# Three schedule changes in a two-stage transformer block on one core: the place of the copies of x, the bank of the right sides, the place of the solver's steps

**Trace summary.** One profiled execution on the slowest core, in us unless ns is written; L12 is line 12 of the kernel. 1 busy time (PEld: TensorE's weight loads), 2 busy tenths in 40 slices (PEclk: granted clock), 3 DMA queues, 4 the chain that ended last, 5 costly groups with the idle time before them and its releaser, 6 DMA issues. The chain is left out here.

```text
span 1849.6 us, 34895 instructions
## 1 busy us (share of the span) xinstructions
PE 1670.2 (90%) x11116; PEld 1611.8 (87%) x11116; DVE 1402.6 (76%) x4553; ACT 831.7 (45%) x1584; POOL 429.4 (23%) x534
## 2 busy tenths in 40 slices
PE   1799999999999999898599898999999999999997
PEld 1698888988888888897499898989999999999997
DVE  2778888888888888886577778786867767777773
ACT  3566666766667665664132222223233333333332
POOL 2433444333443334433100101010101001101100
PEclk9899999999999999999699999999999999999999
DMA  4212122212122211210100101010101101111110
GB/s 120 86 53 59 53 61 64 70 55 56 50 70 64 55 55 49 64 51 28 62 27 27 62 27 52 26 55 26 52 29 52 52 26 52 52 35 43 52 35 20
DMA packets 73292, 93.77 MB, mean 51 GB/s; under 512 B 31823, under 2 KB 51345, under 8 KB 73201
## 3 DMA queue, kind: packets, MB, share of 16 engines
q1 hardware_dynamic: 71616, 91.05, 16.4%
q10 hardware_dynamic: 1584, 1.77, 0.3%
HBM read 53.41 MB, written 39.39 MB: 50 GB/s over the span
## 5 line engine op out<-in xcount | busy, mean ns | idle before, releaser
L409 PE MATMUL bank<-w,b_hid 128*128 128x284 f32 x2304 | 353.8, 309 | 37.5 <-DVE b_hid L1681 36.6
L409 PEld LDWEIGHTS bank<-w,b_hid 128*128 128x128 f32 x2304 | 327.3, 198 | 48.5 <-DVE b_hid L1681 46.0
L409 PE MATMUL bank<-b_xt,w 128*128 128x384 f32 x1536 | 317.8, 342 | 0.0
L409 PEld LDWEIGHTS bank<-b_xt,w 128*128 128x128 f32 x1536 | 268.3, 189 | 0.0
L1604 ACT ACTIVATE b_hid<-bank 128x384 fp32r<-128x384 f32 x256 | 126.0, 492 | 259.9 <-PE bank L1539 259.9
L1638 POOL TENSOR_TENSOR b_yy<-b_yl,bz 128x272 f32<-128x272 f32 x32 | 23.4, 731 | 746.7 <-DMA b_yl<-y_spill 746.7
L1681 DVE SCALAR_TENSOR_TENSOR b_hid<-bank,b_hid 128x384 fp32r<-128x384 f32 x256 | 137.0, 552 | 17.0 <-ACT b_hid L1604 16.3
L879 POOL TENSOR_TENSOR a_h<-a_h,a_ln_g 128x256 f32<-128x256 f32 x64 | 45.4, 731 | 362.4 <-ACT a_h L797 362.4
L660 PE MATMUL bank<-a_ew,a_ek 128*128 128x256 f32 x512 | 119.5, 387 | 4.1 <-ACT a_ek L783 4.0
L905 POOL TENSOR_TENSOR a_ks<-a_kw,a_ks 128x400 fp32r<-128x400 f32 x64 | 102.9, 1609 | 81.5 <-ACT a_ks L832 81.5
L1059 DVE TENSOR_SCALAR a_ck<-bank,a_ln 128x384 f32<-128x384 f32 (+1 forms) x128 | 80.2, 626 | 54.7 <-PE bank L730 50.9
(11 more groups left out here) (221 smaller groups left out, 4064.5 us busy)
## 6 DMA issues: line engine op xcount, KB each, us to landing
a_x<-in_x SPq DMA_DIRECT2D x64, 256.0 KB, 4.5
h_spill<-a_h SPq DMA_DIRECT2D x32, 384.0 KB, 2.4
pq_spill<-a_pq SPq DMA_DIRECT2D x32, 384.0 KB, 2.6
b_pq<-pq_spill SPq DMA_DIRECT2D x32, 384.0 KB, 3.4
b_h<-h_spill SPq DMA_DIRECT2D x32, 384.0 KB, 3.8
out<-b_out SPq DMA_DIRECT2D x32, 384.0 KB, 2.5
a_h<-in_txt SPq DMA_DIRECT2D x32, 128.0 KB, 2.0
a_pk<-in_w SPq DMA_DIRECT2D x1, 568.0 KB, 3.6
```

The costliest lines, as they stand in the source:

```text
L409: mm = pe.matmul(out, a, b, start=start and n == 0, stop=stop and n == len(passes) - 1)
```

**Old kernel.**

- time, median of 3 runs: 1847.57 us (1843.33 to 1848.13)
- time of the profiled execution: 1851.28 us
- its span: 1849.6 us
- mean granted TensorE clock: 0.969
- TensorE busy, matmuls: 1670.2 us (90%), x11116
- VectorE busy: 1402.6 us (76%)
- ScalarE busy: 831.7 us (45%)
- GpSimd busy: 429.4 us (23%)

**Task.**

```python
q, k, v = proj(Wq), proj(Wk), proj(Wv)              # of x: 64 channels, 4 heads, 256 tokens
y = sigmoid(q) * (exp(wb) @ (exp(k) * v)) / (exp(wb) @ exp(k))
h = layernorm(y @ out_w + out_b + x) * g + b
h = concatenate([h, txt], axis=1)                   # 384 tokens x 256
n = layernorm(h)
Q, K, V = heads(n @ Wq.T + bq), heads(n @ Wk.T + bk), heads(n @ Wv.T + bv)   # 16 heads of 16
C_Q, C_K = sq_dists(Q, landmarks(K)), sq_dists(K, landmarks(K))
Phi_Q, Phi_K = exp(-C_Q / t), exp(-C_K / t)
Y = solve(W_kernel, Phi_K.T @ [V, 1])               # one small system per sample and head
h = h + (Phi_Q @ Y)[:, :-1] / (Phi_Q @ Y)[:, -1:] @ Wo.T + bo
h = h + mole(relu(mole(layernorm(h), W1, A1, B1, R1)), W2, A2, B2, R2)
```

**Change tried.** In the first stage all skews but that of the copies of x grow by one. ScalarE's two copies of x move from the middle to the end of its turn; the second now reads the first's result, XS, and not x with a stride of four elements, and the load of x no longer waits for it. The banks are given by hand: they stay as the ring had them, but z, the right sides, goes from bank 0 to bank 5, that of the denominators. In the second stage the solver no longer takes a step behind each low half of hid (8 a turn) and ahead of each step of the inverse deviation (18 a turn), but one ahead of every fourth of those (4 a turn), 11 behind the last low half of hid and 4 behind the low half of xt. That is 19 a turn, so that groups 1 to 3 end later, and their stores move to turns 8, 15 and 23.

```diff
-        order = ([("kv", 0, 1), ("kv", 1, 1), ("q", 0, 1), ("den", 0, 1), ("num", 0, 1)]
-                 + [("cq", i, 4) for i in range(CH)] + [("t", i, 4) for i in range(NT * TB)]
-                 + [("xt", 0, 3), ("xt", 1, 3)] + [("z", i, 4) for i in range(ZB)]
-                 + [("ak", 0, 3), ("ak", 1, 3), ("aq", 0, 3), ("aq", 1, 3), ("h", 0, 1)]
-                 + [("v", i, 3) for i in range(NT)] + [("ck", i, 3) for i in range(CH)])
+        order = ([("kv", 0, 2), ("kv", 1, 2), ("q", 0, 2), ("den", 0, 2), ("num", 0, 2)]
+                 + [("cq", i, 5) for i in range(CH)] + [("t", i, 5) for i in range(NT * TB)]
+                 + [("xt", 0, 4), ("xt", 1, 4)] + [("z", i, 5) for i in range(ZB)]
+                 + [("ak", 0, 4), ("ak", 1, 4), ("aq", 0, 4), ("aq", 1, 4), ("h", 0, 2)]
+                 + [("v", i, 4) for i in range(NT)] + [("ck", i, 4) for i in range(CH)])
...
-        ring = Ring(order, free, t.banks, own={"den": (5,), "num": (6,), "h": (7,)}, shared=range(5))
+        own = {"den": (5,), "num": (6,), "h": (7,)}
+        if solver:
+            own |= {"kv": (0, 1), "q": (2,), "cq": (3, 4), "t": (0, 1, 2), "xt": (3, 4), "z": (5,),
+                    "ak": (1, 2), "aq": (3, 4), "v": (0, 1, 2), "ck": (3, 4)}
+        ring = Ring(order, free, t.banks, own=own, shared=range(5))
...
             def load_x(x):
                 if x.follows(2):
                     sy.wait_ge(xs_low.sem, xs_low.upto(x, back=2))
-                if x.follows(2):
-                    sy.wait_ge(xo_made.sem, xo_made.upto(x, back=2))
...
-                act.activation(XO[0:C, x.par, :, :], X[0:C, x.par, :, :].rearrange("p l h -> p h l"), ACT.Copy)\
-                    .then_inc(xo_made.sem, 1)
+                act.wait_ge(xs_high.sem, xs_high.upto(x))
+                act.activation(XO[0:C, x.par, :, :], XS[0:C, x.par, :, :], ACT.Copy).then_inc(xo_made.sem, 1)
...
-                pipeline(act, [(1, exp_k), (1, exp_q), (3, norm2), (4, kernels_k), (0, split_x), (2, norm1),
-                               (3, take_xt), (4, kernels_q), (3, take("ak")), (3, take("aq")), (0, high_weights)],
-                         peel=6)
+                pipeline(act, [(2, exp_k), (2, exp_q), (4, norm2), (5, kernels_k), (3, norm1), (4, take_xt),
+                               (5, kernels_q), (4, take("ak")), (4, take("aq")), (0, split_x), (0, high_weights)],
+                         peel=8)
...
-                    weave = solver and x.s + (2 if part == 2 else 1) >= 16
-                    inverse_deviation(ve, x, ST, RS, rs_made, part, weave and solver.every_other(ve, 0))
+                    weave = solver and x.s + (3 if part == 2 else 2) >= 17
+                    inverse_deviation(ve, x, ST, RS, rs_made, part, weave and solver.every(2, ve, 0))
...
+            pipeline(ve, [(2, v_exp_k(0)), (2, v_exp_k(1)), (3, stats(2), 1)] + after + [
+                (2, denominator), (5, clamp("cq")), (5, take_turned), (4, low_xt), (2, inverse(0)),
+                (2, inverse(1)), (2, y), (1, low_x), (2, stats_before, 1), (4, low("ak")), (5, right_sides),
+                (4, low("aq")), (4, take_v(0)), (4, take_v(1)), (4, take_v(2)),
+                (2, stats(0), 1), (2, stats(1), 1)] + at_once + ([(0, solve_rest, 4)] if solver else []),
+                     peel=8, unrolled=bool(solver))
...
-    def every_other(self, ve, *groups):
-        return lambda n: n % 2 and next(self.run(ve, *groups), None)
+    def every(self, period, ve, *groups):
+        return lambda n: n % period == period - 1 and next(self.run(ve, *groups), None)
+
+    def advance(self, steps, ve, *groups):
+        for _ in range(steps):
+            next(self.run(ve, *groups), None)
...
-                if x.s in (6, 11, 16):
-                    solver.store(sy, (1, 2, 3)[(x.s - 6) // 5])
-                if x.s == 6:
+                if x.s in (8, 15, 23):
+                    solver.store(sy, {8: 1, 15: 2, 23: 3}[x.s])
+                if x.s == 8:
                     solver.load(sy, 3)
...
-                                      solver and (lambda n: next(solver.run(ve, 1, 2, 3), None)))
...
+                                      solver and solver.every(4, ve, 1, 2, 3))
...
-            extra = [(0, solve)] if solver else []
-            hid = [[(2, low_hid(i))] + extra for i in range(FC)]
-            pipeline(ve, [(1, low_ot)] + hid[0] + hid[1] + [(3, low_zt(1))] + hid[2]
-                     + [(3, finish), (1, residual(0))] + hid[3] + hid[4] + [(1, residual(1)), (1, residual(2))]
-                     + hid[5] + hid[6] + hid[7] + [(1, low_xt), (0, divide(0)), (0, divide(1)), (0, divide(2)),
-                                                   (1, shift(0)), (1, gate(0)), (2, shift(1)), (1, low_zt(0)),
-                                                   (2, gate(1))], peel=6, unrolled=bool(solver))
+            beside = [[(0, solve(n))] if solver else [] for n in (11, 4)]
+            pipeline(ve, [(1, low_ot), (2, low_hid(0)), (2, low_hid(1)), (3, low_zt(1)), (2, low_hid(2)),
+                          (3, finish), (1, residual(0)), (2, low_hid(3)), (2, low_hid(4)), (1, residual(1)),
+                          (1, residual(2)), (2, low_hid(5)), (2, low_hid(6)), (2, low_hid(7))] + beside[0]
+                     + [(1, low_xt)] + beside[1] + [(0, divide(0)), (0, divide(1)), (0, divide(2)), (1, shift(0)),
+                                                    (1, gate(0)), (2, shift(1)), (1, low_zt(0)), (2, gate(1))],
+                     peel=6, unrolled=bool(solver))
```

More of the change, by code:

```diff
@@ L600, in load_group @@
             def load_group(x):
-                for g, when in ((0, 14), (1, 22), (2, 33)):
+                for g, when in ((0, 15), (1, 23), (2, 34)):
                     if x.s == when:
@@ L610, in _ @@
             if solver:
-                pipeline(sy, [(2, load_txt), (6, store_z), (0, load_x), (0, load_weights), (3, store_h), (5, store_w),
-                              (5, store_pq), (0, load_group, 6)], peel=8, unrolled=True)
-            else:
-                pipeline(sy, [(2, load_txt), (6, store_z), (0, load_x), (3, store_h), (5, store_w), (5, store_pq)],
-                         peel=8)
+                pipeline(sy, [(3, load_txt), (7, store_z), (0, load_x), (0, load_weights), (4, store_h), (6, store_w),
+                              (6, store_pq), (0, load_group, 6)], peel=10, unrolled=True)
+            else:
+                pipeline(sy, [(3, load_txt), (7, store_z), (0, load_x), (4, store_h), (6, store_w), (6, store_pq)],
+                         peel=10)
             for stored in (h_stored, pq_stored, z_stored, w_stored):
@@ L764, in _ @@
             step_of |= {s: (lambda i, s=s: distance(s, i)) for s in ("ck", "cq")}
-            pipeline(pe, [(skew, step_of[stage](i)) for stage, i, skew in order], peel=6)
+            pipeline(pe, [(skew, step_of[stage](i)) for stage, i, skew in order], peel=8)
         @block.scalar
@@ L862, in _ @@
             if CH == 2:
-                pipeline(act, [(1, exp_k), (1, exp_q), (3, norm2), (4, kernels_k), (0, split_x), (2, norm1),
-                               (3, take_xt), (4, kernels_q), (3, take("ak")), (3, take("aq")), (0, high_weights)],
-                         peel=6)
-            else:
-                pipeline(act, [(1, exp_k), (1, exp_q), (3, norm2), (0, split_x), (2, norm1), (4, kernels_q),
-                               (3, take_xt), (3, take("ak")), (3, take("aq")), (3, kernels_k)], peel=6)
+                pipeline(act, [(2, exp_k), (2, exp_q), (4, norm2), (5, kernels_k), (3, norm1), (4, take_xt),
+                               (5, kernels_q), (4, take("ak")), (4, take("aq")), (0, split_x), (0, high_weights)],
+                         peel=8)
+            else:
+                pipeline(act, [(2, exp_k), (2, exp_q), (4, norm2), (3, norm1), (5, kernels_q), (4, take_xt),
+                               (4, take("ak")), (4, take("aq")), (0, split_x), (4, kernels_k)], peel=8)
         @block.gpsimd
@@ L931, in low_weights @@
                         po.wait_ge(b_low, n + 1)
-            stages = [(2, affine), (4, system), (3, low_square("ak")), (3, landmarks), (3, low_square("aq"))]
-            pipeline(po, stages + ([(0, low_weights)] if solver else []), peel=6)
+            stages = [(3, affine), (5, system), (4, low_square("ak")), (4, landmarks), (4, low_square("aq"))]
+            pipeline(po, stages + ([(0, low_weights)] if solver else []), peel=8)
         @block.vector
@@ L993, in step @@
                             ve.wait_ge(xn_made.sem, xn_made.upto(x, back=2))
-                    weave = solver and x.s + (2 if part == 2 else 1) >= 16
-                    inverse_deviation(ve, x, ST, RS, rs_made, part, weave and solver.every_other(ve, 0))
+                    weave = solver and x.s + (3 if part == 2 else 2) >= 17
+                    inverse_deviation(ve, x, ST, RS, rs_made, part, weave and solver.every(2, ve, 0))
                 return step
             def solve_rest(x):
```

(11 more changed lines are left out.)

**Forecast.** The prediction took TensorE to set the pace in both stages, so that only its gaps could be gained: 1847.6 - 42 (first stage) - 48 (second) + 5 (start) = 1763 us; it predicted 1764 us, 1742 to 1802.

**Outcome.** New time over old: 0.956, so faster.

| | before | after |
|---|---|---|
| time, median | 1847.85 us (1843.33 to 1849.21) | 1764.73 us (1764.01 to 1769.34) |
| ratio | | 0.956 (95%: 0.9536 to 0.9583) |
| span of the profiled execution | 1849.6 us | 1761.7 us |
| mean granted clock | 0.969 | 0.986 |

What follows compares the result with a forecast made beforehand.

Steps and rivals of the forecast that it cites:

- Two terms of the sum: First stage: 42 of 54 us of TensorE's waits, less 5 us at the start; second stage: 48 of 59 us.
- The forecast's mechanism: Second stage: the solver's steps sit between the low halves of hid, and TensorE waits 36.6 us for those.
- the 59 lost there: Second stage, 925 to 1425 us: 3106 matmuls took 500 us, 441 at the later rate; 48 us taken as gain.
- what 15 short steps need: Second stage: VectorE's own waits, 90.0 and 57.3 us over 32 turns, are 4.6 us a turn, about enough for these.
- gaps and clock together: Second stage: TensorE's gaps and the granted clock, 0.95 against 1.00, together cost 59 us, of which 48 come back.
- the step on the bank of the right sides: First stage: with the denominators' bank, free a stage earlier, TensorE's wait of 35.7 us for a_zm should go.
- The start: First exponentials come behind the second pair of weight copies, 54 us instead of 44; half is hidden, costing 5 us.
- The fear that VectorE would set the pace of the first stage: Strongest way to slower: VectorE paces both stages, late copies of x delay exponentials half a microsecond a turn; 1862 us, slower 0.03.

**Why the prediction was right, and where its steps were not.**

**The time.** 1764 us were forecast, between 1742 and 1802, and 1764.73 measured. Two terms of the sum were off and nearly cancelled: the first stage was to give 37 us, 42 for two of TensorE's waits less 5 for a later start, and gave 30.8, the second was to give 48 and gave 57.1. So the direction and the size are the forecast's; that it came within a microsecond is luck.

**The main cause is the place and the number of the solver's steps in the second stage.** With the second stage changed and the first left as it was the kernel took 1793.46 us, ratio 0.970: 54 to 56 us of the 83. The forecast's mechanism was that solver steps between the low halves of hid (b_hid, the operand that VectorE makes for the next products) hold up TensorE, while VectorE idles later in the same turn. It held. TensorE's wait for b_hid and VectorE's own two waits, for ScalarE's b_xf and for TensorE's banks of o, in 500 us of the turns with the solver, before (925 to 1425 us):

```profile
PE bank L409 <- DVE b_hid L1681: 34.9, 15, 3.5
DVE b_xt L1700 <- ACT b_xf L1597: 48.0, 16, 3.6
DVE b_nm L1657 <- PE bank L1480: 33.3, 16, 2.8
```

And after (890 to 1390 us):

```profile
PE bank L409 <- DVE b_hid L1687: 6.2, 13, 0.8
DVE b_nm L1663 <- PE bank L1486: 3.6, 6, 0.8
DVE b_xt L1706 <- ACT b_xf L1603: 0.5, 1, 0.5
```

VectorE's busy time rose from 381 to 439 us of 500. The size was too small: 11 us of the 59 lost there were left out as a reserve, and only 3 us remained lost.

The forecast named the places, and took VectorE's room as what 15 short steps need; it did not see that 19 steps a turn instead of 26 is a part of its own. With 19 steps at the old places the kernel took 1830.56 us (ratio 0.989) and TensorE still waited 24.6 us for b_hid; with 26 at the new places 1814.32 us (ratio 0.981), and the wait moved to the gates that VectorE makes after the steps, 12.3 us. So the place is worth 1.9% and the number 1.1%, each at either setting of the other. By the lines above the room was 81.3 us in 16 turns, 5.1 us a turn. A step took 0.30 us in the mean in before (112.6 us for 376 between 925 and 1425 us) and 0.27 us with 26 steps at the new places, so by this estimate the 15 steps that after puts there need 4.1 to 4.5 us and fit; the 22 of the run with 26 need 5.8 to 6.6 us and do not.

**A part of that gain is clock.** Before, 3106 matmuls took 464.3 us of TensorE's time between 925 and 1425 us; at the later rate, 2820 in 397.5 us, they would take 438. The other 26 us fit the lower clock: a granted 0.95 of 500 us leaves out 25. In the trace of before the clock falls behind 13 of the 15 stops for hid in these 500 us. Four windows of one turn, columns length, PE, PEld, DVE, ACT and POOL busy, granted clock, DMA share, GB/s:

```profile
1014.00:1022.00 8.00, 8.00 (x54) 8.00 (x53) 7.52 (x28) 1.98 (x5) 0.72 (x1) 1.00 0.45 149
1022.00:1030.00 8.00, 4.50 (x27) 4.21 (x26) 7.96 (x33) 2.57 (x5) 1.84 (x1) 0.88 0.00 1
1030.00:1038.00 8.00, 8.00 (x48) 7.99 (x48) 1.81 (x7) 1.75 (x4) 0.00 (x0) 0.70 0.01 2
1038.00:1046.00 8.00, 8.00 (x61) 7.95 (x61) 6.26 (x30) 2.04 (x6) 0.00 (x0) 1.00 0.00 0
```

TensorE stops for 3.5 us (4.50 busy of 8), and in the next 8 us, in which it has no gap, the clock is at 0.70 and 48 matmuls get done instead of 61. In shorter windows it is 0.50 from 1029 to 1033 us and 1.00 from 1035 us on, so the 0.70 is a mean of two levels. The Trainium skill, page "TensorE: Matmul & The Clock Gate", section "What's actually happening", says that TensorE is throttled by default, to 1.2 GHz, and that activity releases it to 2.4 GHz; the trace agrees with two such levels, 0.50 and 1.00. The forecast counted gaps and clock together, from rows at either rate, and that is why the term came near.

**The first stage: the step on the bank of the right sides failed.** The forecast took two of TensorE's waits on VectorE, for the bank of the right sides (a_zm, 35.7 us) and for the low half of xt (a_xt, 18.2 us), as separate costs, and the larger as the one that the new bank gives back. With the bank alone the kernel took 1845.94 us, ratio 0.9992 (0.9974 to 1.0009): the wait for a_zm went, and 29.4 us for a_xt and 20.8 us for the low half of q (a_qt) stood in its place, 50.2 us between 100 and 850 us where before 51.9 were. What held the turn then was ScalarE, which reached its copies of xt late because 4.0 us of copies of x stood ahead of them: VectorE's wait for its copies of xt grew, from 56.8 to 67.4 us in the same stretch, and with one microsecond less of copies TensorE's wait for a_xt fell to 7.7 us. With the copies moved, the second made shorter and the skews grown, but the bank left as it was, the kernel took 1829.51 us (ratio 0.990), with a_xt gone and 34.7 us for a_zm left; by the starts of the last distance product the bank adds 12.6 us on top of that. Not more, since VectorE makes the low half of q right behind the right sides, and TensorE waits for that instead, 22.4 us in after and not at all with the old bank. A TensorE that waits at two places of a turn gets the time of the one only once the other doesn't absorb it.

**And the cheaper copy gives nearly all of the first stage's gain without the move.** The change also makes the second copy shorter, since it reads the first's result and not x with a stride of four elements: 1.06 us instead of 2.07. The forecast left this out. With the copies at their old place, the second one shorter and the bank changed, the kernel took 1821.91 us (ratio 0.985), 27 us less than before; the whole change to the first stage is worth 26 to 29 us (0.956 against 0.970, and 1793.46 - 1764.73). By the traces the move, with the skews, brings the end of the stage 5.0 us further forward: it costs 6.2 us at the start (the first distance product at 101.2 instead of 95.0 us) and saves 11.2 us behind it. What the move would give with the long copy is not shown. The Trainium skill, page "Advanced Engine Details and Errata", section "SBUF Cachelines", says that accesses pay when each falls on another line of 16 bytes; four elements of x are 16 bytes, and the two durations agree with it.

**The start** was forecast at 5 us and measured at 4.4 us, by the first distance products (96.8 and 101.2 us). The fear that VectorE would set the pace of the first stage came true in part: the new wait for a_qt, 22.4 us in all, is on VectorE's low half of q. Without the start the stage gained 35.2 us, where the forecast had 42 of 53.9 us of waits.

**What to carry to other kernels.**

When small dependent work is woven into an in-order engine, put it where that engine itself waits in its turn, and count how much that wait holds, here 5.1 us a turn: place and number are separate levers. A wait that the profile books on one result can be worth nothing alone, if the same engine would only arrive earlier at the next late result; look for what is late in each of the places, and test them together. Before a copy is moved out of the way, see whether it can be made shorter: here this, with the new bank, gave 27 us, and all the changes to the first stage 26 to 29.

**What the runs showed of the hardware that was not expected.**

Stops of the same total went with more loss of clock where they were long. In the turns with the solver TensorE's longest stop was 3.5 us before, 2.6 us with 19 steps at the old places, 1.7 us with 26 at the new ones and 0.8 us in after, and the granted clock over some 500 us was 0.95, 0.98, 1.00 and 1.00 (the third from 930 us on, behind a fall that belongs to the stage's start). The total of the stops fell along with the longest, but in the first stage of before TensorE stopped twice in nearly every turn, 49 us in all between 100 and 800 us, the same 7% as in the turns with the solver, none over 1.5 us, and the clock was 1.00. The length alone does not decide: before, the clock fell behind a stop of 1.52 us and not behind one of 1.98 us, and in after it did not fall behind one of 3.35 us that ended at 886.6 us. This is an observation of these stretches; no run was made to vary the length of a stop alone.
